# Stage one of a fused attention and expert kernel: who splits the value weights, who makes the bias rows, and when

**Profile.** One profiled execution on the slowest core, in us unless ns is written; L12 is line 12 of the kernel. 1 busy time (PEld: TensorE's weight loads), 2 busy tenths in 40 slices (PEclk: granted clock), 3 DMA queues, 4 the chain that ended last, 5 costly groups with the idle time before them and its releaser, 6 DMA issues. The chain is left out here.

```text
span 2024.7 us, 35431 instructions
## 1 busy us (share of the span) xinstructions
PE 1873.6 (93%) x10050; PEld 1557.3 (77%) x10050; DVE 1476.2 (73%) x2785; ACT 1145.8 (57%) x2414; POOL 691.5 (34%) x523
## 2 busy tenths in 40 slices
PE   4999989959999989999899999999997999978999
PEld 2678877847888878878778888788886889966777
DVE  6767777437877777888678787788876667655875
ACT  1345545236666657666567676667775677751221
POOL 1047721053111322110531114211103766738773
PEclk9999999979999999999999999999998999998999
DMA  5234323142131211221121212111314899967742
GB/s 205 100 115 125 115 98 109 51 127 58 44 88 40 55 48 48 74 63 38 49 53 50 82 38 61 45 53 27 100 32 151 292 319 310 311 215 242 269 164 93
DMA packets 139130, 230.52 MB, mean 114 GB/s; under 512 B 29921, under 2 KB 71009, under 8 KB 132456
## 3 DMA queue, kind: packets, MB, share of 16 engines
q1 hardware_dynamic: 63568, 141.41, 20.9%
q10 hardware_dynamic: 60568, 62.11, 10.2%
q0 software_dynamic: 14848, 25.26, 4.3%
HBM read 173.97 MB, written 67.31 MB: 119 GB/s over the span
## 5 line engine op out<-in xcount | busy, mean ns | idle before, releaser
L850 ACT ACTIVATE pt_hi<-p_tr 128x512 fp32r<-128x512 f32 (+3 forms) x640 | 342.4, 535 | 283.0 <-PE p_tr L1000 273.2
L932 DVE TENSOR_TENSOR pt_lo<-p_tr,pt_hi 128x512 fp32r<-128x512 f32 (+3 forms) x640 | 390.2, 610 | 121.4 <-ACT pt_hi L850 114.3
L836 ACT ACTIVATE prob<-p_s,row_min 128x512 f32<-128x512 f32 (+3 forms) x640 | 397.5, 621 | 83.6 <-DVE row_min L925 38.3
L1000 PE MATMUL p_tr<-cst,prob 128*128 128x128 f32 x2176 | 344.2, 273 | 6.9 <-issue 6.6
L1000 PEld LDWEIGHTS p_tr<-cst,prob 128*128 128x128 f32 x2176 | 271.2, 141 | 65.7 <-issue 7.6
L73 PE MATMUL p_o<-pt_hi,v_hi 128*128 128x512 f32 (+3 forms) x640 | 285.5, 446 | 36.5 <-DVE head_out L950 33.4
L764 POOL TENSOR_TENSOR q_hi<-pair_raw,cst 128x512 fp32r<-128x512 f32 x64 | 82.5, 1289 | 668.7 <-PE p_s L979 593.0
L908 DVE TENSOR_REDUCE chunk_min<-p_s 128x1 f32<-128x512 f32 (+1 forms) x384 | 251.6, 655 | 35.5 <-PE p_s L979 29.8
L977 PE MATMUL p_s<-k_hi,q_hi 128*128 128x512 f32 (+3 forms) x640 | 240.1, 375 | 24.8 <-POOL k_lo L767 14.1
L75 PE MATMUL p_o<-pt_hi,v_lo 128*128 128x512 f32 (+3 forms) x640 | 235.5, 368 | 0.0
L74 PE MATMUL p_o<-pt_lo,v_hi 128*128 128x512 f32 (+3 forms) x640 | 234.3, 366 | 0.0
(11 more groups left out here) (204 smaller groups left out, 3841.4 us busy)
## 6 DMA issues: line engine op xcount, KB each, us to landing
pair_raw<-in_wgu SPq DMA_DIRECT2D x32, 1024.0 KB, 7.7
qk_heads<-t SPq DMA_DIRECT2D x80, 256.0 KB, 2.5
pair_raw<-qk_heads SPq DMA_DIRECT2D x80, 256.0 KB, 3.3
inv_cols<-inverse_sums ACTq DMA_DIRECT2D x64, 256.0 KB, 3.2
o_heads<-head_out ACTq DMA_DIRECT2D x64, 256.0 KB, 2.4
pair_raw<-o_heads SPq DMA_DIRECT2D x16, 1024.0 KB, 5.9
dn_raw<-in_wdn ACTq DMA_DIRECT2D x30, 512.0 KB, 6.3
expert_rows<-rows_out ACTq DMA_DIRECT2D x32, 384.0 KB, 4.1
```

Of the source, the lines that this page charges most:

```text
L836: nc.scalar.activation(prob[:, at:at + w], p_s[:, m % SRING, 0:w], ACT.Exp, bias=row_min[:, row % NRING:row % NRING + 1], scale=-1.0, accu ...
L850: nc.scalar.activation(pt_hi[:, m % PRING, x:TG], p_t[:, m % TRING, x:TG], ACT.Copy)\
L932: v.tensor_tensor(pt_lo[:, m % PRING, x:TG], p_t[:, m % TRING, x:TG], pt_hi[:, m % PRING, x:TG].bitcast(F32), ALU.subtract).then_inc(pt_re ...
L1000: last = nc.tensor.transpose(p_t[:, m % TRING, i * P:(i + 1) * P], prob[:, at:at + P], ident)
```

**Timings so far.**

| | before |
|---|---|
| median of three runs | 2023.84 us (2022.05 to 2029.07) |
| the profiled execution, its span | 2026.52 us, 2024.7 us |
| TensorE busy over the span | 1873.6 us (93%) |
| TensorE busy in 0 to 20 us | 0.00 us |
| in 20 to 40 us | 11.91 us |
| in 40 to 60 us | 17.44 us |
| in 60 to 80 us | 16.86 us |
| in 80 to 250 us | all of it |
| in 250 to 300 us | 44.71 us |

**Task.**

```python
xn = _layernorm(x, axis=-1)
s = _L0_attn_ref(xn, Wq, bq, Wk, bk, Wv, bv, Wo, bo)     # v = xn @ Wv + bv ; ... ; out @ Wo + bo
g = _silu(_L0_ffn_ref(xn, gate_w, bias, w_gate, w_up, w_down, sg, su, sd))
                                                         # logits = xn @ gate_w.T ; shared: sg, su, sd
return x + s * g
```

**Change tried.** ScalarE makes `wv_hi`, and VectorE makes `wv_lo` in two halves between the transposed tiles of the first group. GpSimd makes the bias rows, those of `bv` at the start and those of `bo` after the last transposed tile. The first four x tiles are loaded in two halves ahead of the constants, and the statistics of the second and third group's successors are taken one tile at a time behind each transposed tile. The shared gate weights are split in four quarters (eight GpSimd operations), each released by the count of rotated units. Waits are parted accordingly (`gw_ready`, `one_ready`, `x_half_loaded`).

```diff
--- before.py
+++ after.py
@@ -87,6 +87,7 @@
         bv, bv_parts = sb("bv_rows", [2, C]), sb("bv_parts", [2, C], F32R)
         one_r = keep["one_r"]
         bo, bo_parts = sb("bo_rows", [2, C]), keep["bo_parts"]
+        top_row = sb("top_row", [2, C])
         gw = sb("gw", [P, NC, E])
         gw_hi, gw_lo = sb("gw_hi", [P, NC, E], F32R), sb("gw_lo", [P, NC, E], F32R)
         ebias = sb("ebias", [P, E])
@@ -127,6 +128,8 @@
         p_pos = p_t[:, 0, :].rearrange("p (n e) -> p n e", e=E)
 
         x_loaded = [sem(f"x_loaded{q}") for q in range(NG)]
+        x_half_loaded, gw_loaded, bias_chain = sem("x_half_loaded"), sem("gw_loaded"), sem("bias_chain")
+        gw_ready, one_ready = sem("gw_ready"), sem("one_ready")
         const_loaded, small_loaded, wv_loaded, rope_loaded, tok_loaded = (
             sem(n) for n in ("const_loaded", "small_loaded", "wv_loaded", "rope_loaded", "tok_loaded"))
         var_ready, sd_ready, xn_ready, xn_stored = (sem(n) for n in ("var_ready", "sd_ready", "xn_ready", "xn_stored"))
@@ -165,11 +168,12 @@
         @block.sync
         def _(sp):
 
+            sp.dma_start(xn[:, 0:2, :], xv[:, 0:2, :]).then_inc(x_half_loaded, 16)
+            sp.dma_start(xn[:, 2:4, :], xv[:, 2:4, :]).then_inc(x_loaded[0], 16)
             sp.dma_start(cst[:, :], ins["cst"]).then_inc(const_loaded, 16)
-            for q in range(NG):
+            sp.dma_start(wv[:, :, :], ins["wv"]).then_inc(wv_loaded, 16)
+            for q in range(1, NG):
                 sp.dma_start(xn[:, 4 * q:4 * q + 4, :], xv[:, 4 * q:4 * q + 4, :]).then_inc(x_loaded[q], 16)
-                if q == 0:
-                    sp.dma_start(wv[:, :, :], ins["wv"]).then_inc(wv_loaded, 16)
             sp.dma_start(rope[:, :, :], ins["rope"]).then_inc(rope_loaded, 16)
             for b in range(2):
                 sp.dma_start(w_raw[:, b, :], ins["wqk"][b]).then_inc(w_loaded[b], 16)
@@ -216,12 +220,28 @@
             pool.memset(zero_u[:, :], 0).then_inc(zero_ready, 1)
 
             pool.wait_ge(const_loaded, 16)
-            pool.wait_ge(wv_loaded, 16)
-            nc.gpsimd.tensor_tensor(wv_hi.rearrange("p c (a b) -> p c a b", b=P), wv.rearrange("p c (a b) -> p c a b", b=P),
-                                    cst[:, C_ONES:C_ONES + P].unsqueeze(1).unsqueeze(1).to_broadcast([P, NC, C // P, P]),
-                                    ALU.mult).then_inc(wv_hi_ready, 1)
-            pool.wait_ge(wv_hi_ready, 1)
-            nc.gpsimd.tensor_tensor(wv_lo[:, :, :], wv[:, :, :], wv_hi[:, :, :].bitcast(F32), ALU.subtract).then_inc(wv_ready, 1)
+            pool.wait_ge(small_loaded, 48)
+            first, second, unit = (cst[0:2, C_ID + k:C_ID + k + 1].to_broadcast([2, C]) for k in (0, 1, C_ONES - C_ID))
+            bias_steps = [0]
+
+            def bias_link(out, left, right, op):
+
+                bias_steps[0] += 1
+                nc.gpsimd.tensor_tensor(out, left, right, op).then_inc(bias_chain, 1)
+                pool.wait_ge(bias_chain, bias_steps[0])
+
+            def bias_rows(raw, top_row, parts):
+
+                bias_link(parts[:, :], raw[:, :], unit, ALU.mult)
+                bias_link(raw[:, :], raw[:, :], parts[:, :].bitcast(F32), ALU.subtract)
+                bias_link(raw[:, :], raw[:, :], second, ALU.mult)
+                bias_link(top_row[:, :], parts[:, :].bitcast(F32), first, ALU.mult)
+                nc.gpsimd.tensor_tensor(parts[:, :], top_row[:, :], raw[:, :], ALU.add).then_inc(parts_ready, 1)
+
+            bias_rows(bv, top_row, bv_parts)
+            pool.wait_ge(xt_ready, NT)
+            pool.wait_ge(parts_ready, 1)
+            bias_rows(bo, top_row, bo_parts)
             pool.wait_ge(tok_loaded, 16)
             pool.wait_ge(table_cleared, 16)
             pool.wait_ge(route_ready, 1)
@@ -235,20 +255,25 @@
             pool.wait_ge(v_psum, NT)
             ones = cst[:, C_ONES:C_ONES + P].unsqueeze(1).unsqueeze(1)
             blocks = lambda m: m.rearrange("p c (a b) -> p c a b", b=P)
-            nc.gpsimd.tensor_tensor(blocks(sgu_hi), blocks(sgu), ones.to_broadcast([P, NC, C // P, P]), ALU.mult)\
-              .then_inc(shared_hi_ready, 1)
-            pool.wait_ge(shared_hi_ready, 1)
-            nc.gpsimd.tensor_tensor(sgu_lo[:, :, :], sgu, sgu_hi[:, :, :].bitcast(F32), ALU.subtract).then_inc(shared_ready, 1)
+            for c in range(NC):
+                one = slice(c, c + 1)
+                pool.wait_ge(rot_ready, 8 * c + 48)
+                nc.gpsimd.tensor_tensor(blocks(sgu_hi[:, one, :]), blocks(sgu[:, one, :]), ones.to_broadcast([P, 1, C // P, P]), ALU.mult)\
+                  .then_inc(shared_hi_ready, 1)
+                pool.wait_ge(shared_hi_ready, c + 1)
+                pool.wait_ge(rot_ready, 8 * c + 52)
+                nc.gpsimd.tensor_tensor(sgu_lo[:, one, :], sgu[:, one, :], sgu_hi[:, one, :].bitcast(F32), ALU.subtract)\
+                  .then_inc(shared_ready, 1)
             pool.wait_ge(qk_psum, 4 * ROPED)
             nc.gpsimd.tensor_tensor(blocks(sdn_hi), blocks(sdn), ones.to_broadcast([P, NI, C // P, P]), ALU.mult)\
               .then_inc(shared_hi_ready, 1)
-            pool.wait_ge(shared_hi_ready, 2)
+            pool.wait_ge(shared_hi_ready, NC + 1)
             nc.gpsimd.tensor_tensor(sdn_lo[:, :, :], sdn, sdn_hi[:, :, :].bitcast(F32), ALU.subtract).then_inc(shared_ready, 1)
             pool.wait_ge(scattered, 16 * NT * K)
 
         @block.scalar
         def _(act):
-            act.dma_start(gw[:, :, :], ins["gate_w"]).then_inc(small_loaded, 16)
+            act.dma_start(gw[:, :, :], ins["gate_w"]).then_inc(gw_loaded, 16)
             act.dma_start(bv[:, :], ins["bv"].rearrange("a c -> (a c)").partition_broadcast(2)).then_inc(small_loaded, 16)
             act.dma_start(bo[:, :], ins["bo"].rearrange("a c -> (a c)").partition_broadcast(2)).then_inc(small_loaded, 16)
             act.dma_start(ebias[:, :], ins["ebias"].partition_broadcast(P)).then_inc(small_loaded, 16)
@@ -281,6 +306,8 @@
                 nc.scalar.activation(w_hi[:, b, :], w_raw[:, b, 0:C], ACT.Copy).then_inc(w_hi_ready, 1)
 
             deviation(0)
+            act.wait_ge(wv_loaded, 16)
+            nc.scalar.activation(wv_hi[:, :, :], wv[:, :, :], ACT.Copy).then_inc(wv_hi_ready, 1)
             do = {"transpose": transposed, "logits": logits, "values": value_rows}
             for what, at in FRONT:
                 do[what](at)
@@ -353,12 +380,21 @@
                 v.tensor_tensor(w_lo[:, b, :], w_raw[:, b, 0:C], w_hi[:, b, :].bitcast(F32), ALU.subtract).then_inc(w_ready, 1)
 
 
+            def statistics(tiles):
+                for t in tiles:
+                    last = v.bn_stats(stats[:, t, :], xn[:, t, :])
+                return last
+
+            def rest_of_values(c):
+                v.tensor_tensor(wv_lo[:, c:c + 2, :], wv[:, c:c + 2, :], wv_hi[:, c:c + 2, :].bitcast(F32),
+                                ALU.subtract).then_inc(wv_ready, 1)
+
+            dve.wait_ge(x_half_loaded, 16)
+            statistics((0, 1))
+            dve.wait_ge(x_loaded[0], 16)
+            link(statistics((2, 3)))
             for q in range(NG):
-                dve.wait_ge(x_loaded[q], 16)
                 s = slice(4 * q, 4 * q + 4)
-                for t in range(4 * q, 4 * q + 4):
-                    last = v.bn_stats(stats[:, t, :], xn[:, t, :])
-                link(last)
                 for t in range(4 * q, 4 * q + 4):
                     last = v.bn_aggr(mv[:, t, :], stats[:, t, :])
                 link(last)
@@ -378,27 +414,25 @@
                     col = slice(t * P, (t + 1) * P)
                     v.tensor_tensor(xt_lo[:, :, col], p_t[:, t % 2, :].rearrange("p (c n) -> p c n", c=NC),
                                     xt_hi[:, :, col].bitcast(F32), ALU.subtract).then_inc(xt_ready, 1)
+                    if t == 1:
+                        dve.wait_ge(wv_hi_ready, 1)
+                        rest_of_values(0)
+                    if 0 < q < NG - 1:
+                        dve.wait_ge(x_loaded[q + 1], 16)
+                        last = statistics((t + 4,))
                 if q == 0:
+                    rest_of_values(2)
+                    dve.wait_ge(gw_loaded, 16)
+                    link(v.tensor_copy(gw_hi[:, :, :], gw[:, :, :]))
+                    v.tensor_tensor(gw_lo[:, :, :], gw[:, :, :], gw_hi[:, :, :].bitcast(F32), ALU.subtract).then_inc(gw_ready, 1)
                     dve.wait_ge(const_loaded, 16)
-                    dve.wait_ge(small_loaded, 64)
-                    v.tensor_copy(ones_b[:, :], cst[:, C_ONES:C_ONES + P])
-                    v.tensor_copy(upper_b[:, :], cst[:, C_UPPER:C_UPPER + P])
-                    v.tensor_copy(one_r[:, :], cst[0:2, C_ONES:C_ONES + P])
-                    v.tensor_copy(gw_hi[:, :, :], gw[:, :, :])
-                    v.tensor_copy(bo_parts[:, :], bo[:, :])
-                    link(v.tensor_copy(bv_parts[:, :], bv[:, :]))
```

(30 more changed lines are left out.)

**Predicted.** The opening was taken as bound by the first normalised rows on VectorE, what follows by TensorE and VectorE about equally. 2023.84 less 11.1 (opening) and 4.5 (shared gate split) gave about 2008 us, range 2002 to 2016.

**Effect.** The kernel now needs 0.88% less time.

| | before | changed |
|---|---|---|
| median of four runs each, same chip | 2025.89 us (2022.05 to 2029.07) | 2007.99 us (2007.08 to 2008.39) |
| ratio, 95% interval | | 0.9912 [0.9892, 0.9932] |
| the profiled execution, its span | 2026.52 us, 2024.7 us | 2008.39 us, 2006.6 us |
| first transpose | 20.88 us | 9.99 us |
| first value matmul | 31.98 us | 19.27 us |

The kernel became 17.9 us faster. From the changed kernel's page: TensorE's work is what it was, 1873.4 us busy (1873.6 before) in a shorter span.

A forecast was written before the change was run, and what follows sets the result against it.

The forecast's parts named there:

- the first normalised rows (`xn`): Opening: these, not the load, are the path; two small VectorE operations took 4.30 and 4.35 us beside GpSimd's value split.
- four of GpSimd's bias operations: Opening: of five 512-column operations, about 1.1 us each, four still hold a small VectorE operation; first transpose about 13.5 us.
- just in time: Opening: ScalarE's `wv_hi`, about 2.4 us, starts at 10.87 and ends about 13.3 us, soon enough for the first transpose.
- two halves of `wv_lo`: Opening: they add some 2.6 us to VectorE between transposed tiles; first value matmul near 20.8 us, 11 us earlier.
- the interleaved statistics: Behind the first value matmul, TensorE and VectorE bind about equally; these give nothing, perhaps 0.5 us either way.
- splitting the shared weights in quarters: Query and key heads: slices of about 1.1 us remove 4.5 us of TensorE's 5.3 us wait for `w_lo`.
- the bias rows of `bo`: After the front: the second set of bias rows runs beside routing, and TensorE does not wait for it.
- The rival: Ten bias operations and eight slices each hold VectorE where TensorE waits: about 20 us, ending near 2030 us; slower: 0.02.
- The sum, 15.6 us: Whole kernel: 11.1 us from the opening and 4.5 us from the shared gate split, taken off 2023.84 us.

**Why the prediction was right, and where its sum was not.**

The forecast was about 2008 us, the median is 2007.99 us. The main cause of the gain is that long GpSimd operations no longer hold VectorE where TensorE waits for it. In the front, two VectorE operations of 128x4 elements, on which the first transpose hangs, lasted 4.30 and 4.35 us beside GpSimd's split of the value weights and last 0.16 and 0.17 us now. That is 8.3 of the 10.9 us by which the first transpose comes earlier; the rest is mainly that x is loaded first and its statistics begin at 4.72 us for 7.50. In the query and key heads two more, of 0.68 us by themselves, lasted 5.21 and 4.35 us beside the split of the shared weights, and TensorE stood for 5.3 us behind them. The heads now begin 14.4 us earlier (100.85 for 115.22 us) and take 224.5 us for 231.5.

Each half gains without the other: with the shared weights split whole again the changed kernel took 2017.06 us, and with the quarters alone the kernel before took 2019.02 us, for 2007.99 changed and 2025.9 to 2027.4 before. Within the front the parts are not all separated. With the loads alone the first value matmul came 6.8 us earlier, with everything but the loads 8.9, with both 12.7; how much of what the loads alone do not bring is the split moved off GpSimd, and how much is TensorE asking later for the bias rows, no run shows.

**That the first normalised rows (`xn`) were held by GpSimd's value split: right.** The two VectorE operations that took 4.30 and 4.35 us for 128x4 elements take 0.16 and 0.17 us now. The Trainium skill's page "SBUF — State Buffer", section "Who interferes with whom", says that VectorE and GpSimd share one pair of SBUF ports as an exclusive lock, and that a VectorE operation comes under it when it has two SBUF inputs or runs in a mode that uses both ports. The traces agree in each of these rows: held were a multiply with both inputs in SBUF (4.30 us), an operation of one SBUF tile with constants (4.35 us), a cast from SBUF (4.51 us) and a multiply of two SBUF tiles in the heads (5.21 and 4.35 us); not held, beside the same kind of GpSimd operation, were `xt_lo`, which reads one operand from PSUM (0.69 us), and the reciprocal (0.18 us).

**That four of GpSimd's bias operations would still hold the small operations, first transpose at 13.5 us: wrong, it came at 9.99.** The five operations began at 10.25 us, when the small operations were done (the last of the two once held ended at 9.07). They held the xn operations, which took 3.67 us for 1.91. With the old load order put back, two of the four small operations were held (0.78 and 1.12 us for 0.16 and 0.17), xn took 4.20 us, and the first transpose came at 14.88 us.

**That `wv_hi` on ScalarE, "just in time", and two halves of `wv_lo` set the first value matmul, at 20.8 us: the chain ended as forecast, the term was 1.6 us too small, and two misses partly cancelled.** The matmul was released by `wv_lo` and came at 19.27 us, 12.7 us earlier than before for a forecast 11.1. The halves took 2.44 us (forecast 2.6). `wv_hi` ended at 13.34 us (forecast 13.3), but it began 0.6 us later than forecast and took 1.91 us for the forecast 2.4. And it was not just in time: ScalarE's evictions `xt_hi` waited behind it until 13.24 us, and TensorE stood for 2.76 us before the third tile's transpose; with the loads alone, where GpSimd makes `wv_hi`, the first eviction began at 10.88 us. So the way from the first transpose to the value matmul took 9.3 us for the forecast 7.3, which ate 2 of the 3.5 us by which the first transpose came before its forecast. With the bias rows back on VectorE the matmul came at 18.95 us: neither they nor the bias operations' holds decided it.

At the beginning of the heads the gain is 14.4 us. Half a microsecond more lies between the first values and the second group, the interleaved statistics take 0.45 us back, and the other 1.6 us come behind the fourth group's first transpose. There the trace of before has a stretch at half clock, between 64 and 69 us (granted clock 0.71 from 64 to 66 us and 0.50 from 66 to 68), and the changed trace has none. Five of the eight profiled kernels have such a stretch between 30 and 69 us; the one with the changed front and the whole split has it and begins its heads at 102.58 us. So the front is worth 12.6 to 14.4 us, and what lies above 12.6 is not to be counted on.

**That the interleaved statistics give nothing, half a microsecond either way: right.** With the statistics of the third and fourth group in a block again, TensorE went from the second group's to the fourth's first transpose in 19.21 us, against 19.69 interleaved.

**That splitting the shared weights in quarters is worth 4.5 of the 5.3 us wait: this is the term that was mis-sized.** The quarters are worth 7.0 us: the heads took 224.5 us in all five kernels with quarters and 231.5, 231.6 and 233.0 us in the three without. All of the wait went, and behind the wait there was a stretch at the half level of 1.2 GHz, which the sum left out. In the trace of before, the granted clock was 0.62 from 266 to 267 us, 0.50 from 267 to 269, 0.67 from 269 to 270 and 1.00 from there: it fell at the end of the 5.3 us for which TensorE stood, and rose when matmuls had run again. From its windows (length, busy of PE, PEld, DVE, ACT, POOL with counts, granted clock, DMA share, GB/s):

```profile
263.00:265.00 2.00, 0.00 (x0) 0.00 (x0) 2.00 (x2) 0.00 (x0) 1.48 (x1) 1.00 0.00 0
...
266.00:267.00 1.00, 0.63 (x2) 0.55 (x3) 1.00 (x3) 0.45 (x1) 0.00 (x0) 0.62 0.34 135
267.00:268.00 1.00, 1.00 (x4) 0.81 (x3) 1.00 (x2) 0.00 (x0) 0.00 (x0) 0.50 0.33 127
```

The Trainium skill's page "TensorE: Matmul & The Clock Gate", section "What's actually happening", says that the half rate is the default and that activity releases it, and these rows agree. The wait of 5.3 us cost 7.0, 7.1 and 8.5 us in the three traces that have it.

**That the bias rows of `bo` cost TensorE nothing: right, though they ran mostly ahead of the routing and not beside it.** GpSimd ran them in 6.04 us between 51.91 and 58.27 us, and the routing begins at 57.05 us. VectorE's `w_lo` took 1.10 us for 0.69 beside them. TensorE's only wait in that time, 0.7 us for a ScalarE operation, stands in all eight traces, also where VectorE makes these rows.

**The rival, that 18 short GpSimd operations would each hold VectorE where TensorE waits: it did not come.** VectorE was held, for instance by 1.8 us over four xn operations and 1.8 us at the first slice, but TensorE waited for neither; in the whole of the heads it waited for 0.2 us.

**The sum, 15.6 us, was 5.8 us short of stage one's 21.4 us; that the time came out as forecast is in part luck.** The sum was taken off 2023.84 us, the median of three runs of the kernel before; four runs gave 2025.89 us, and these 2.05 us make up most of the difference between the forecast gain of 15.6 us and the measured 17.9. The median moved by 17.9 us (the interval of the ratio, times 2025.89 us, is 13.8 to 21.9 us, which holds 21.4). Of stage one's 21.4 us the profiled executions keep 18.1 (2008.39 against 2026.52 us), because the later stages took 3.3 us longer: from the shared expert on 1681.3 us changed, 1678.0 before. Nothing shows that the change itself gives time back there: over the same stages, the eight profiled kernels took 1674.9 to 1687.2 us, and the experts' stage alone 283.9 to 291.6 us (285.9 before, 291.3 changed, 284.2 with the bias rows back on VectorE and nearly the same stage one). The code of these stages is the same in all of them. Why one execution takes longer there was not tried and stays open.

**What to carry to other kernels.**

When a VectorE operation of a few elements takes microseconds, look at what GpSimd runs at that moment: the long operation need not be on the critical path to set it. Moving it, cutting it into slices, or letting the small operations get through before it starts all helped here. Two of them that take away the same hold do not add in full (6.8 and 8.9 us alone, 12.7 together at the first value matmul), while the two that take away different holds, in the front and in the heads, do add in the traces. Price a wait of TensorE with what follows it: here 5.3 us of standing cost 7.0 us or more, since the granted clock fell to half while it stood. Before an operation is moved to another engine, look at what that engine does next: `wv_hi` on ScalarE kept the evictions waiting, and TensorE with them. A forecast that hits the time is to be checked term by term in the trace, because run-to-run differences of a few microseconds in other stages can cover errors of that size.

**What the runs showed of the hardware that was not expected.**

The hold works both ways, and in two traces a start 0.16 us apart or less decided it. In the changed kernel GpSimd's last bias operation and VectorE's first half of `wv_lo` are both listed at 15.06 us; VectorE took its 1.22 us and GpSimd 2.34 us. In the kernel with the statistics in a block GpSimd began 0.16 us ahead (14.78 and 14.94 us) and took 1.26, while VectorE's same operation took 2.18.

GpSimd's time goes by the elements in a row and hardly by the partitions: where nothing held it, 1.03 to 1.33 us for 2x512 elements, 1.29 to 1.33 us for 128x512, 4.49 us for 128x2048. So an operation on a bias row of two partitions keeps GpSimd busy nearly as long as one on a quarter of the shared weights.

The granted clock of the windows reads 1.00 from 0 to 40 us although the first value matmuls of the changed kernel follow each other at 0.43 us (19.83, 20.26 and 20.68 us) and those from 24.9 us on at 0.23 us. 0.43 us is also their spacing in the trace of before where the granted clock reads 0.50 (267 to 269 us), and 0.23 us where it reads 1.00. So at the beginning of these traces the spacing of matmuls tells the clock, and the listed number does not.
